# A four-layer graph network: second attentions by tiles with x added by TensorE, joint scores and two batches in layer 3, an earlier softmax in layer 2

### Which function is being tuned?

```python
edge_index = stack([src, dst])          # 4352 edges on 256 nodes, the same in all layers
x = layernorm(x + L0(x))                # GAT: 8 heads of 768, elu, then GAT with 1 head of 768
x = layernorm(x + L1(x))                # GCN with self loops: h = x @ W, normalised sum over edges, + b
x = layernorm(x + L2(x))                # GAT with self loops: 4 heads of 512, elu, then 1 head of 768
x = layernorm(x + L3(x))                # GAT, 12 heads of 64, one 64x64 W for all, residual product, relu

def gat_layer(x, W, a_s, a_d, b):       # every head; the second attention is the one with one head
    h = x @ W
    e = leaky_relu((h @ a_s)[src] + (h @ a_d)[dst], 0.2)
    e = exp(e - segment_max(e, dst)[dst])
    alpha = e / (segment_sum(e, dst)[dst] + 1e-16)
    return segment_sum(h[src] * alpha, dst) + b
```

### What does the change do?

- Second attentions: the scores are taken from PSUM as the banks of the sum are complete (a part of 256 columns first, the last 512 after), the spreading waits for the source scores alone, and softmax, turning and messages go tile by tile. The weights are divided by their sum before they are turned. x plus bias is added by a product with the identity in the same PSUM group; moments and normalisation read that PSUM, and y is no longer written.
- Layer 3: the score columns are appended to the 128 columns of each block's product (132 wide), which are copied out in four pieces; there are two batches of six heads; the first batch's additions come after the last weights; the late residual product comes before the last two aggregations.
- Layer 2: scores of head 1 are spread before head 0 is aggregated, its count and turning come sooner, and its exps come before head 0's elu on ScalarE.
- Start: 4 products with zeros for 16, 9 of the 34 chunks of edge counting ahead of the first product for 15. Fewer products with zeros elsewhere.

```diff
-    EARLY, BETWEEN, PER_BLOCK = 7, 4, 4
-    LEAD = EARLY + 2 * BETWEEN
+    EARLY, LEAD, PER_BLOCK = 5, 9, 5
-        WARM_START, WARM_SCORES, WARM_SOFTMAX, WARM_NORM = 16, 8, 13, 10
+        CLEARED, WARM_SCORES, WARM_TURN, WARM_NORM = 4, 2, 3, 6
-        batches3 = [(0, HG), (HG, H3 - 2), (H3 - 2, H3)]
+        batches3 = [(0, HG), (HG, H3)]
...
+            def second_scores(a):                                   # VectorE
...
+                for e in range(2):
+                    dve.tensor_tensor_reduce(product[:, e, shared], acc_ps[:, D:2 * BANK], ..., part_score[:, e:e + 1])
+                for e, score in enumerate((score_src, score_dst)):
+                    dve.tensor_tensor_reduce(product[:, e, :], acc_ps[:, 0:D], ..., score[:, 0:1])
+                h_low(a, 0)
+                dve.wait_ge(sum_done, T * (n + 1))
+                for e, score in enumerate((score_src, score_dst)):
+                    dve.tensor_tensor_reduce(product[:, e, rest], acc_ps[:, 2 * BANK:3 * BANK], vectors[:, e, rest],
+                                             1.0, part_score[:, e:e + 1], ALU.mult, ALU.add, score[:, 1:2])
...
+            def second_attention(a):                                # ScalarE
+                high_sum(0)
+                for d in range(T):
+                    ... Prelu of tile d, Exp of tile d ...
+                    if d == 0:
+                        high_sum(1)
+                for d in range(T):
+                    act.activation(at_hi[:, :, d * P:(d + 1) * P], second_turned(d), ACT.Copy)
...
             def second_softmax(a, masks):                           # VectorE
+                for d in range(T):
+                    ... mask and maximum of tile d, neg_top, neg_max ...
+                tile_weights(0)                                     # times counts, reciprocal, scaled
                 h_low(a, 1)
+                tile_weights(1)
+                for d in range(T):
+                    ... at_lo of tile d ...
...
+            def second_norm(l):
+                for t in range(T):
+                    for c in range(2):
+                        dve.wait_ge(out_done, 2 * (T * l + t) + c + 1)
+                        moments(t, c, whole(t))
+                        if (t, c) == (1, 0) and l == 0:
+                            scaled_norm(0)
+                    variance(l, t)
+                if l:
+                    scaled_norm(0)
+                scaled_norm(1)
...
+            def second_attention(l, a):                             # TensorE
+                add_x(0, 1)
+                keep_warm(acc_ps[:, 0:BANK], WARM_SCORES)
+                spread_scores(a)
+                add_x(0, 0)
+                add_x(1, 0)
+                add_x(1, 1)
+                turn_tile_of(0)
+                keep_warm(acc_ps[:, 0:BANK], WARM_TURN)
+                ... messages of tile 0, turn_tile_of(1) among them, messages of tile 1 ...
...
-                elu_sum(L2, 0, 0)
-                elu_sum(L2, 0, 1)
-                z_low(L2, 0, 0)
-                z_low(L2, 0, 1)
+                head_count(L2, 1, looped)
+                elu(L2, 0)
                 low_half(u + 3)
-                head_count(L2, 1, looped)
...
                 if (t, k) == (1, 0):
+                    spread_scores(H0 + 2)
                     aggregate(L2, 0)
-                if (t, k) == (1, 1):
-                    spread_scores(H0 + 2)
-            product_z(L2, 0, range(2))
-            turn_attention(L2, 1)
-            product_z(L2, 0, range(2, 4))
+                if (t, k) == (1, KD - 2):
+                    turn_attention(L2, 1)
+            product_z(L2, 0, range(4))
...
                 if p == 4:
-                    finish3(0)
-            finish3(1)
-            finish3(2)
+                    invert3(0)
+                    scale3(0, 0)
+                    scale3(0, 1)
+            add3(0, 0)
+            add3(0, 1)
+            invert3(1)
             for t in range(T):
+                scale3(1, t)
+            for t in range(T):
+                add3(1, t)
                 variance(3, t)
...
                 for k in range(KD):
-                    ins = product3(scored_ps[:, t, k, :], t, k, w3_att[:, k, :])
...
+                    ins = product3(wide_ps(t, k // KU)[:, k % KU, :], t, k, w3[:, k, :])
```

More of the change, by code:

```diff
@@ L271, in gnn_kernel @@
         exp_counted = sem("exp_counted")
+        part_scored = sem("part_scored")
+        tile_scaled = sem("tile_scaled")
+        tile_max_ready = sem("tile_max_ready")
+        tile_counted = sem("tile_counted")
+        tile_rdenom_ready = sem("tile_rdenom_ready")
+        tile_weighted = sem("tile_weighted")
+        tile_attn_turned = sem("tile_attn_turned")
+        tile_at_ready = sem("tile_at_ready")
+        tile_at_lo_ready = sem("tile_at_lo_ready")
         rdenom_ready = sem("rdenom_ready")
@@ L378, in h_home, with heads_to, second_turned @@
             return (a if a < H0 else a - H0 - 1) % 2
+        def heads_to(a):
+            return a + 1 if a < H0 else a
+        def second_turned(d):
+            ps = misc_ps[:, 0:N] if d == 0 else acc_ps[:, 0:N]
+            return ps.rearrange("p (s n) -> p s n", s=T)
         def parts_of(a):
@@ L629, in _ @@
             high_block(5)
+            steps(c for c in stepped if c in behind[4])
             high_half(2)
@@ L735, in _ @@
             for t in range(T):
-                act.wait_ge(ft3_done, t + 1)
-                act.activation(ft3[:, t, :, 0:C3], heads_ps[:, 2 * t * BANK:2 * t * BANK + D]
-                               .rearrange("p (h c) -> p h c", h=H3), ACT.Copy).then_inc(ft3_ready, 1)
+                for b in range(2):
+                    act.wait_ge(ft3_done, 2 * t + b + 1)
+                    act.activation(ft3[:, t, b * HG:(b + 1) * HG, 0:C3].rearrange("p (k c) n -> p k c n", c=2),
+                                   wide_ps(t, b)[:, :, 0:P].rearrange("p k (c n) -> p k c n", c=2), ACT.Copy)\
+                        .then_inc(ft3_ready, 1)
             def exps3(p):
@@ L833, in at_low @@
             def at_low(a):
-                dve.wait_ge(at_ready, a + 1)
+                dve.wait_ge(at_ready, heads_to(a))
                 dve.tensor_tensor(at_lo[:, :, :].rearrange("p s n -> p (s n)"), misc_ps[:, :],
                                   at_hi[:, :, :].bitcast(F32).rearrange("p s n -> p (s n)"), ALU.subtract).then_inc(at_lo_ready, 1)
+            def second_scores(a):
+                n = seconds.index(a)
+                vectors = att_vec[:, a % 2, :, :]
+                shared = slice(0, D - BANK)
+                rest = slice(D - BANK, D)
+                dve.wait_ge(vec_landed[a % 2], 32 * (a // 2 + 1))
+                dve.wait_ge(sum_done, T * n + 1)
+                for e in range(2):
+                    dve.tensor_tensor_reduce(product[:, e, shared], acc_ps[:, D:2 * BANK], vectors[:, e, shared],
+                                             1.0, 0.0, ALU.mult, ALU.add, part_score[:, e:e + 1]).then_inc(part_scored, 1)
+                for e, score in enumerate((score_src, score_dst)):
+                    dve.wait_ge(part_scored, 2 * n + e + 1)
+                    dve.tensor_tensor_reduce(product[:, e, :], acc_ps[:, 0:D], vectors[:, e, :],
+                                             1.0, 0.0, ALU.mult, ALU.add, score[:, 0:1]).then_inc(scores_ready, 1)
+                h_low(a, 0)
+                dve.wait_ge(sum_done, T * (n + 1))
+                for e, score in enumerate((score_src, score_dst)):
+                    dve.wait_ge(scores_ready, a * 2 * T + e + 1)
+                    dve.tensor_tensor_reduce(product[:, e, rest], acc_ps[:, 2 * BANK:3 * BANK], vectors[:, e, rest],
+                                             1.0, part_score[:, e:e + 1], ALU.mult, ALU.add, score[:, 1:2])\
+                        .then_inc(scores_ready, 1)
             def scores(a, width, t):
@@ L840, in scores @@
                     dve.wait_ge(vec_landed[a % 2], 32 * (a // 2 + 1))
-                second = a in (H0, H0 + H2 + 1)
                 h = h_raw[:, h_home(a), t, 0:width]
[L843 to L846, removed]
+                if a < H0:
                     dve.wait_ge(h_copied, a * T + t + 1)
@@ L1013, in second_softmax, with tile_weights @@
             def second_softmax(a, masks):
[L1014 to L1017, removed]
-                h_low(a, 1)
[L1019 to L1024, removed]
+                n = T * seconds.index(a)
+                counts, missing = masks
+                def tile_weights(d):
+                    one = slice(d, d + 1)
+                    dve.wait_ge(exp_ready, a * T + d + 1)
+                    dve.tensor_tensor_reduce(attn[:, d, :], expd[:, d, :], counts[:, d, :], 1.0, ATT_EPS,
+                                             ALU.mult, ALU.add, denom[:, one]).then_inc(tile_counted, 1)
+                    dve.wait_ge(tile_counted, n + d + 1)
+                    dve.reciprocal(rdenom[:, one], denom[:, one]).then_inc(tile_rdenom_ready, 1)
```

(115 more changed lines are left out.)

157 lines of the change are left out of this document (65 added, 92 removed).

### Where does the old version spend its time?

The page is one execution under the profiler, slowest core; times in us unless marked ns, Lnnn a source line. Parts: engine busy times, 40 slices in busy tenths (PEclk is TensorE's granted clock), DMA queues, the critical chain, the costliest instruction groups (busy, mean ns, idle before and its releaser), DMA issues.

```text
span 448.6 us, 6606 instructions
## 1 busy us (share of the span) xinstructions
PE 427.1 (95%) x2539; PEld 373.6 (83%) x2539; DVE 334.1 (74%) x700; ACT 248.6 (55%) x372; POOL 11.2 (2%) x30
## 2 busy tenths in 40 slices
PE   8999999999999999999999998999979999989972
PEld 7888888889889889898899877878868888779962
DVE  6888798795885887977875565875598982654785
ACT  7864874745756647546585421244467753225930
POOL 1000000000000000000000001020000000010001
PEclk9999999999999999999999999999999999999985
DMA  8968758368276383482752052434447420000001
GB/s 293 349 237 255 251 192 296 110 212 249 68 248 209 105 270 118 159 259 80 256 210 72 26 159 73 133 106 140 164 156 241 143 72 0 1 1 1 0 2 70
DMA packets 25279, 67.15 MB, mean 150 GB/s; under 512 B 2144, under 2 KB 2208, under 8 KB 25248
## 3 DMA queue, kind: packets, MB, share of 16 engines
q1 hardware_dynamic: 25104, 66.71, 45.6%
q10 hardware_dynamic: 144, 0.02, 0.0%
HBM read 65.94 MB, written 0.79 MB: 149 GB/s over the span
## 4 chain that ended last, share of the span: by engine, by line
PE 83%; DVE 10%; ACT 3%; issue 2%; POOL 1%; POOLq 0%; DVEq 0%
PE heads_ps L1299 25%; PE acc_ps L1327 24%; PE heads_ps L1408 11%; PE acc_ps L1351 4%; PE acc_ps L1299 3%; PE misc_ps L1358 2%; PE misc_ps L1437 2%; PE misc_ps L1378 2%; DVE stats L926 1%; PE heads_ps L1444 1%; DVE w_lo L808 1%; PE acc_ps L1549 1%; PE heads_ps L1641 1%; DVE product L855 1%; DVE z L1027 1%
## 5 line engine op out<-in xcount | busy, mean ns | idle before, releaser
L808 DVE TENSOR_TENSOR w_lo<-w_raw,w_hi 128x2304 fp32r<-128x2304 f32 (+1 forms) x48 | 109.4, 2287 | 18.0 <-ACT w_hi L516 17.9
L516 ACT ACTIVATE w_hi<-w_raw 128x2304 fp32r<-128x2304 f32 (+1 forms) x48 | 91.3, 1909 | 17.7 <-PE heads_ps L1299 13.6
L1299 PE MATMUL heads_ps<-w_hi,xt_hi 128*128 128x512 f32 x216 | 63.5, 357 | 0.0
L1299 PE MATMUL heads_ps<-w_hi,xt_lo 128*128 128x512 f32 x216 | 62.1, 351 | 0.0
L1299 PE MATMUL heads_ps<-w_lo,xt_hi 128*128 128x512 f32 x216 | 61.6, 348 | 0.0
L1327 PE MATMUL acc_ps<-w_hi,z_hi 128*128 128x512 f32 x216 | 47.5, 341 | 1.7 <-ACT z_hi L585 1.7
L899 DVE SCALAR_TENSOR_TENSOR z<-heads_ps,bias_one,z 128x256 f32<-128x256 f32 x64 | 27.7, 478 | 25.8 <-ACT z L577 25.8
L1327 PE MATMUL acc_ps<-w_lo,z_hi 128*128 128x512 f32 x216 | 46.5, 337 | 0.0
L1327 PE MATMUL acc_ps<-w_hi,z_lo 128*128 128x512 f32 x216 | 46.4, 337 | 0.0
L572 ACT ACTIVATE z<-heads_ps,bias_neg 128x256 f32<-128x256 f32 x64 | 26.6, 467 | 26.4 <-PE heads_ps L1408 26.4
L1327 PEld LDWEIGHTS acc_ps<-w_lo,z_hi 128*128 128x128 f32 x216 | 36.8, 188 | 4.9
(11 more groups left out here) (196 smaller groups left out, 696.7 us busy)
## 6 DMA issues: line engine op xcount, KB each, us to landing
w_raw<-in_L_gnn_W SPq DMA_DIRECT2D x32, 1152.0 KB, 5.7
w_raw<-in_L_gnn_W SPq DMA_DIRECT2D x16, 768.0 KB, 4.7
homes<-in_L_gnn_a_src SPq DMA_DIRECT2D x9, 384.0 KB, 5.2
homes<-in_L_gnn_a_dst SPq DMA_DIRECT2D x9, 384.0 KB, 6.8
w_raw<-in_L_gnn_W SPq DMA_DIRECT2D x6, 384.0 KB, 6.2
xb<-in_L_gnn_b SPq DMA_DIRECT2D x6, 384.0 KB, 4.9
homes<-in_L_gnn_att_src SPq DMA_DIRECT2D x4, 256.0 KB, 4.3
homes<-in_L_gnn_att_dst SPq DMA_DIRECT2D x4, 256.0 KB, 5.4
```

The source lines that it names most:

```text
L516: act.activation(w_hi[:, u % SLOTS, 0:size], w_raw[:, u % RAWS, 0:size], ACT.Copy).then_inc(split_hi, 1)
L808: dve.tensor_tensor(w_lo[:, j, 0:size], w_raw[:, u % RAWS, 0:size], w_hi[:, j, 0:size].bitcast(F32), ALU.subtract).then_inc(split_lo, 1)
L1299: ins = pe.matmul(to[:, q:q + size], x_part[:, k, tile_k], w_part[:, o + q:o + q + size], start=opens and not (shared and t == 1 and n == ...
```

### How long did it take before?

| what | value |
|---|---|
| time, median of 3 runs | 449.97 us (449.96 to 450.15) |
| the profiled execution, its own time | 450.44 us |
| span of that execution | 448.6 us |
| TensorE matmul busy | 427.1 us (95%) |
| VectorE busy | 334.1 us (74%) |
| ScalarE busy | 248.6 us (55%) |
| share of the chain that ended last: TensorE, VectorE, ScalarE | 83%, 10%, 3% |

### What was predicted before the run?

TensorE was taken to bound most of the kernel, but the change to act where VectorE, ScalarE and TensorE take turns. Six gains, 3.6 + 2.5 + 2.0 + 3.3 + 2.3 + 1.2 = 14.9 us, less 1.4, gave 436.5 us, between 431 and 443.

### What happened to the run time?

Faster: a run takes 2.9% less time than it did.

The changed kernel takes 437.12 us (median of 4 runs, 436.70 to 437.36) where the kernel before, run beside it, takes 450.06 us: a ratio of 0.9708, 95% interval 0.9691 to 0.9725, or 12.9 us. The profiled execution took 437.15 us, with a span of 435.4 us against 448.6.

The account below looks back on a forecast made before the run.

Parts of the forecast that it names:

- new waits: Whole kernel: 1.4 us taken off the summed gains for waits the change might newly cause.
- start: Kernel's start: 12 products with zeros go, but VectorE, ScalarE and the DMA engines are busy, so only 1.2 us gained.
- layer 0's second attention: Layer 0, 263.2 to 282.9 us: mask starts 0.9 us sooner, products that mix x end 3.6 us sooner.
- layer 2's earlier softmax: Gap in layer 2 where TensorE idles 2.7 of 11 us: the earlier softmax gives back 2.3 us.
- layer 2's second attention: Layer 2, same form as layer 0's, less time to hide the scores' new order: x_nat comes 2.5 us sooner.
- layer 3's begin: From x_nat to layer 3's first leaky relu, 8.0 us: twelve narrow products go, ft3 copies stand less ahead; 2.0 us gained.
- tail: Layer 3's end: with additions deferred TensorE neither waits as long nor falls to 1.2 GHz; end 3.3 us sooner.
- The other side: After both second attentions: TensorE waits, then gets 1.2 GHz for some 20 us each; about 455 us; chance of slower 0.04.

### Why was the prediction nearly right, and which terms were off?

The prediction summed six gains, 14.9 us, took off 1.4 for new waits, and gave 436.5 us; the kernel took 437.12. The direction, the six places and the mechanism in five of them held; at the start it didn't. The terms came out like this:

| term | predicted | by the traces |
|---|---|---|
| start | 1.2 | 0.4 |
| layer 0's second attention | 3.6 | 2.8 |
| layer 2's earlier softmax | 2.3 | 3.25 |
| layer 2's second attention | 2.5 | 1.97 |
| layer 3's begin | 2.0 | 1.71 |
| tail | 3.3 | 3.24 |

The measured terms add up to 13.3 us, 1.6 less than the sum of 14.9. The 1.4 us taken off for new waits came close to that by luck: what it covered were terms set too large. The one new wait of that size, 1.39 us of TensorE ahead of layer 2's scores, lies inside the term of that second attention.

**The main cause.** The kernel is 12.9 us faster because engines take turns less in five stretches, and because in one of them, the tail, TensorE no longer falls to half the clock; VectorE and ScalarE are as busy as before (335.0 and 248.3 us against 334.1 and 248.6). The largest shares are the two second attentions (4.7 us together), layer 2's order (3.25) and the tail (3.24). Each of the three was tested by undoing it or by doing part of it alone. With layer 2's order put back alone the kernel took 440.18 us, TensorE's waits of 1.7 and 1.0 us returned, and 3.15 us were lost in that stretch. With both tiles of a second attention turned before the first messages it took 440.86 us, 1.6 us lost in each of the two; with x added by VectorE again, 440.30 us, of which the trace shows 0.97 us in layer 0, 2.29 in layer 2 and 1.63 in layer 3's begin, part of the last two at half the clock. The two losses, some 3 us each, cannot be added up, since together they would undo more than the 4.7 us that were gained. The tail is taken up below; the start and layer 3's begin, 2.1 us together, were not tested.

**Layer 2's earlier softmax, the term that was most undersized.** The prediction took TensorE's idle time there, 2.7 of 11 us, for the most that could be had, and 2.3 for the likely gain. It was 3.25. A product of 512 columns counts as busy for 0.39 us, but the next one starts 0.23 us after it. So ahead of a wait the last 0.16 us of "busy" overlaps with no other product, and the first four products behind it took 0.94 us where the others took 0.86. Two such waits make 2.69 + 0.32 + 0.16 = 3.2 us, an estimate from those rows. The Trainium skill, TensorE: Matmul & The Clock Gate, section "Single matmul latency", gives (398 + N)/2.4 ns for one bf16 matmul at the full clock, and section "Back-to-back issue gap" gives N/2.4 + 2.5 ns as the isolated gap: by estimate 379 and 216 ns for 512 columns. The trace's 0.39 and 0.23 us agree within some hundredths, but the profile models the ends of matmuls, so only the 0.23 us, a distance of two starts, is measured. In "Back-to-back issue gap" the Trainium skill also has about 131 ns for N = 512 in a sustained stream of weight loads and matmuls; the trace, with new weights for each product, has 0.23 us, and that decides here.

**The second attentions, oversized by 0.8 and 0.5 us.** The prediction said that two additions per tile leave VectorE. They did, but the normalisation now reads PSUM: 1.08 us for a tile of 768 columns, where from y it took 0.63 to 0.68. That gives back 0.4 us per tile. The division by the sum, which had been part of those additions, is now an instruction of 0.35 us per tile ahead of the turning. So of the 1.2 us per tile that left (0.72 and 0.47), 0.8 us came back in another place; how much of it lies on the path was not tested by itself. The Trainium skill, VectorE: DVE Perf Modes, section "Why PSUM operands drop a tier", says that an operand in PSUM rules out the mode that needs both SBUF read ports and holds fp32 to the single rate. The trace agrees in direction: the same operation takes 1.08 us from PSUM and 0.68 from SBUF. The mask start in layer 0 came 0.8 us sooner after the last product of the sum, near the 0.9 that was said; in layer 2 it was 0.27, less, as the prediction had it. The overlap of messages with softmax was given no price of its own; without it 1.6 us go in each second attention.

**The start, the term that failed.** The prediction counted 1.2 us because 12 products with zeros went. The first product with weights did start 1.77 us sooner, but only 0.49 us are left by the first product of head 1: six chunks of edge counting were not removed, only moved between the products, and at 1.11 us per five they take 1.3 us there. The price was in the trace of the kernel before, 0.89 us for four such chunks between two products; work that is moved behind a start must be taken off the gain at the start. That the start gave 0.4 us rests on the two traces alone; no run tried it.

**The tail, sized rightly, for the reason given in the main.** The prediction said that with the first batch's additions deferred TensorE would neither wait as long nor fall to 1.2 GHz. In the changed kernel the last 28 products run at 1.00, and the 2.85 us wait is gone. Keeping TensorE busy in that wait with 13 products of zeros in the kernel before, and nothing else, gained 2.06 us in the trace (1.8 in the medians), against the 3.24 of the whole change: the clock alone. Putting only the first batch's additions back into the loop cost 1.95 us in the trace, and 1.5 in the median of 438.66 us: TensorE waited 1.77 us, the clock fell to 0.55, and the eight last products took 1.77 us in place of 1.06. How the remaining 1.2 us divide between the order of the additions, two batches for three and the earlier residual product was not tried.

**Layer 3's begin** gained 1.71 us of the 2.0 that were said. The 24 wide products took 2.75 us by the chain, where the 44 before took 4.91; but VectorE takes out the score columns behind ScalarE's copies, and TensorE waits 0.79 us for them. This rests on the traces alone.

**The other side** was that far fewer products with zeros would leave TensorE at 1.2 GHz for some 20 us after each second attention. In the changed kernel the clock was 1.00 until TensorE's last product. With none of the products with zeros left in the second attentions the kernel took 437.97 us, 0.85 more: the clock fell once, after a wait of 2.14 us, and was full again by 387 us, some 5 us after that wait's end. The danger was real in kind, but it cost 0.85 us and not some 18.

### What carries over to other kernels?

Where busy times of two engines stay the same and a chain of waits runs through them, count gains by matching the same points in both traces; and when TensorE idles, add to each wait what its busy time hides, here some 0.24 us: 0.16 ahead of it and 0.08 behind. A short wait late in a kernel can cost more than its length through the clock: first see what the engine is granted after it, then either move other work into the wait or fill it. Moving an addition into a PSUM group is worth doing, but price the reads from PSUM that follow, and take moved work off the place where it lands.

### What did the runs show of the hardware?

- The granted clock fell after waits of 2.85 us (kernel before, tail), 2.14 us (no products with zeros), 1.82 us (x by VectorE, layer 2) and 1.77 us (additions in the loop), in the last three only 1.1 to 1.5 us after work had begun again. It stayed at 1.00 over a wait of 1.70 us in the kernel before (ahead of layer 2's products with z_hi) and of 1.39 us in the changed kernel. With x by VectorE it also fell behind two waits of 1.31 and 0.66 us with six small products between them. So the length of one wait did not decide it alone, and what else did stays open.
- By the distance of starts TensorE at 1.2 GHz took about 1.9 times as long in the tail: 1.76 us for eight products of 65 columns against 0.93, and 2.67 for twelve of 128 columns against 1.39 (kernel before, without and with TensorE kept busy). The profile's busy times have less of it, 2.87 against 1.55 for the twelve, since the modelled end of the last product counts in both.
- VectorE's tensor_scalar of 128x768 took 1.08 us from PSUM and 0.68 us from SBUF; its batch-norm moments of 384 columns took 0.55 to 0.57 us from either.
